# Attention's two ends overlapped with the feed-forward parts beside it, expert choice in two parts, and the scan head's squares reordered

### What does this kernel compute?

```python
x = x + 0.5 * _L0_ffn_ref(_layernorm(x))      # 1: experts: softmax, top 6 of 16, SwiGLU
x = x + _L0_attn_ref(_layernorm(x))           # 2: selective scan (conv, dt/B/C norms, softplus)
x = x + 0.5 * _L0_ffn_ref(_layernorm(x))      # 3: the same experts
x = x + 0.5 * _L1_ffn_ref(_layernorm(x))      # 4: feed-forward, 1024 wide
x = x + _L1_attn_ref(_layernorm(x))           # 5: causal attention, 16 heads of 16, ALiBi
x = x + 0.5 * _L1_ffn_ref(_layernorm(x))      # 6: feed-forward again
```

### Which lines change?

- Attention's weights, masks and biases are loaded as soon as stage 4 has split its own weights, and split at steps 12 to 14 of stage 4. The q and k rows of the first four head pairs of chunk 0 are projected at steps 15 and 16 and rounded at 16 and 17 (the helpers `project`, `rows_hi` and `rows_lo` become methods, with the same bodies). Attention then begins with its first scores and does q1, k1 and the values in between. Its buffers are laid out anew so that they don't overlap with stage 4's.
- At attention's end stage 6 takes over as stage 4 does: its first weight tiles are split in the last two units, its first gate and up products are issued before attention's last output product, and the norm of attention's last chunk is threaded through stage 6's first steps.
- `choose` is cut at the exponential: the maximum and the subtraction in one step, the rest in the next; the gates follow a step later.
- In the scan head ScalarE squares both projections first, and the second weighting moves behind both means; VectorE's order is changed to fit.

The diff, cut to its core:

```diff
-        over = red.unsqueeze(2).broadcast_to([P, t, NEXP])
-        if self.n == 1:
+        if part != 1:
+            over = red.unsqueeze(2).broadcast_to([P, t, NEXP])
             e.wait_ge(self.r_lg.sem, self.r_lg.at(1, c))
-        else:
-            e.wait_ge(self.r_lg.sem, self.r_lg.at(1, NCH - 1))
-        logits = bank[:, 0:t * NEXP].rearrange("p (j x) -> p j x", j=t)
-        step(e.tensor_reduce(red, logits, AX_X, ALU.max))
-        step(e.tensor_tensor(lg, logits, over, ALU.subtract))
+            logits = bank[:, 0:t * NEXP].rearrange("p (j x) -> p j x", j=t)
+            step(e.tensor_reduce(red, logits, AX_X, ALU.max))
+            step(e.tensor_tensor(lg, logits, over, ALU.subtract), wait=(part is None))
+        if part == 0:
+            return
+        e.wait_ge(self.r_v.sem, self.r_v.at(2, c))
...
-        if (g == 0 and c == 0 and self.handed) or (self.guest and j < 10):
+        if (g == 0 and c == 0 and self.handed) or (self.guest and j < 11):
             return self.before, NCH - 1, j
...
-    ACT_SLOTS = {3: 1, 4: 3, 6: 4, 7: 5, 9: 6}
+    PE_SLOTS = {2: 1, 3: 3, 5: 4, 6: 5, 9: 6}
+    ACT_SLOTS = {3: 1, 4: 3, 6: 4, 7: 5, 10: 6}
...
     def tensor(self, e):
-        if not self.guest:
...
             self.down(e, j)
+            if self.beside:
+                self.beside.beside_pe(e, j)
...
                 tail.act(e, c, self.ACT_SLOTS[t])
-            if self.hands and j == self.N - 2:
+            if self.beside:
+                self.beside.beside_act(e, j)
+            elif self.hands and j == self.N - 2:
                 self.next.early_hi(e, 0)
-        if self.hands:
+        if self.hands and not self.beside:
             self.next.early_hi(e, 1)
-        elif not self.lends:
+        elif not (self.hands or self.lends):
             self.tail.final(self.tail.act, e, self.next and self.next.lead_act)
...
-            if tt == 7 and self.guest:
-                tail.choose(e, tc, tail.bank())
-            if self.hands and j == self.N - 2:
+            if tt in (7, 8) and self.guest:
+                tail.choose(e, tc, tail.bank(), tt - 7)
+            if self.beside:
+                self.beside.beside_dve(e, j)
+            elif self.hands and j == self.N - 2:
                 self.next.early_lo(e, 0)
         self.take(e, NCH * self.NG - 1)
-        if self.hands:
+        if self.hands and not self.beside:
             self.next.early_lo(e, 1)
-        elif not self.lends:
+        elif not (self.hands or self.lends):
             self.tail.final(self.tail.dve, e, self.next and self.next.lead_dve)
...
     TURN = {4: 0, 8: 1, 12: 2, 16: 3}
-    GATES = {6: 0, 10: 1, 14: 2, 18: 3}
+    GATES = {7: 0, 11: 1, 15: 2, 19: 3}
...
-            t.choose(e, self.TURN[j], self.k.psum[:, 4, :])
+            t.choose(e, self.TURN[j], self.k.psum[:, 4, :], 0)
+        if j - 1 in self.TURN:
+            t.choose(e, self.TURN[j - 1], self.k.psum[:, 4, :], 1)
         if j in self.BLOCKS:
...
         e.wait_ge(self.s_one.sem, self.s_one.at(3))
         self.prev.freed(e)
         for it, bank in ((("h0", 0), 0), (("h1", 0), 1), (("v0", 0), None), (("h2", 0), 2), (("v1", 0), None),
-                         (("h3", 0), 3), (("v2", 0), None), (("v3", 0), None), (("xp0", 0), 5), (("ms0", 0), 2),
-                         (("xp1", 0), 6), (("ms1", 0), 3), (("dt0", 0), 5), (("dt1", 0), 6)):
+                         (("h3", 0), 3), (("v2", 0), None), (("v3", 0), None)):
             take(it, bank)
+        for i in range(2):
+            squares(0, i, 5 + i)
+        weighted(0, 0, 5)
+        for i in range(2):
+            take((f"ms{i}", 0), 2 + i)
+        weighted(0, 1, 6)
+        for i in range(2):
+            take((f"dt{i}", 0), 5 + i)
         log(0, 0)
         for q in range(2):
...
-        for i in range(2):
-            self.normed(e, 0, i)
+        self.normed(e, 0, 0)
+        tail.both(e, NCH - 1, 0)
+        self.normed(e, 0, 1)
         e.memset(ps[:, 0:4, :].rearrange("p b (s t) -> p (b s) t", s=2)[:, :, 0], 0.0).then_inc(self.s_zero.sem, 1)
         e.wait_ge(self.s_nm.sem, self.s_nm.at(2))
         e.tensor_copy(self.bc[0:2 * NST, 0, :], self.wt[1][:]).then_inc(self.s_bH.sem, 1)
         rows_lo(0)
-        for p in range(2):
-            tail.both(e, NCH - 1, p)
+        tail.both(e, NCH - 1, 1)
         self.first_steps(e)
         e.wait_ge(self.s_b0.sem, self.s_b0.at(1))
...
+        self.p0, self.p1 = new("p0", [P, 3, 4, P]), new("p1", [P, 3, 4, SEQ])
+        self.v = new("v", [P, 4, self.PAIRS, 3 * HD])
+        assert a.off <= k.arena + Glu.FFN_LOW
+        a.off = k.arena + Glu.FFN_LOW
         self.st = [new(f"stack{i}", [P, KB, 4, CHUNK], F32R) for i in range(2)]
-        self.pt = new("pT", [P, 2, 3, CHUNK])
-        self.stH = new("rows_hi", [P, 2, CHUNK], F32R)
-        assert a.off == k.arena + Glu.FFN_LOW
         W = KB * HID
...
     def sync(self, e):
         self.prev.prev.freed(e)
+        e.wait_ge(self.prev.s_wH.sem, self.prev.s_wH.at(FFN_TILES))
+        e.wait_ge(self.prev.s_wL.sem, self.prev.s_wL.at(FFN_TILES))
...
-        self.prev.freed(e)
         for kb in range(KB):
...
         e.wait_ge(self.s_load.sem, self.s_load.at(16 * self.LOADS))
-        e.memset(self.v[:], 0.0).then_inc(self.s_one.sem, 1)
         for c in range(NCH - 1):
             bias(c)
+        self.prev.freed(e)
+        e.memset(self.v[:], 0.0).then_inc(self.s_one.sem, 1)
         divide(0)
         for n in range(self.N):
...
-        if prior is None:
-            return
-        name, c = prior
+        name, c = self.prior[job]
...
+    def beside_pe(self, e, j):
+        if j == 15:
+            e.wait_ge(self.s_wl.sem, self.s_wl.at(1))
+            self.project(e, "q0", 0, 4)
+        if j == 16:
+            self.project(e, "k0", 0, 7)
+        if j == 18:
+            e.wait_ge(self.s_lo.sem, self.s_lo.at(2))
...
-        e.wait_ge(self.s_wl.sem, self.s_wl.at(1))
-        self.before.ready(e, NCH - 2)
+        e.wait_ge(self.s_fill.sem, self.s_fill.at(16 * 6 * KB))
+        scores(0)
+        self.project(e, "q1", 0, 3)
+        self.project(e, "k1", 0, 4)
+        scores(1)
         self.prev.taken(e, NCH - 1)
-        for i, name in enumerate(("q0", "k0", "q1", "k1")):
-            project(name, 0, i)
-        for p in range(2):
-            values(0, p, 4 + p)
-        e.wait_ge(self.s_fill.sem, self.s_fill.at(16 * 6 * KB))
-        e.wait_ge(self.s_lo.sem, self.s_lo.at(3))
-        scores(0)
-        scores(1)
+        values(0, 0, 5)
+        values(0, 1, self.BANK)
         for n in range(self.N):
             c, u = divmod(n, self.UNITS)
             if n + 2 < self.N:
                 scores(n + 2)
             job(c, u, 0)
+            if n == 0:
+                e.wait_ge(self.s_lo.sem, self.s_lo.at(4))
+                e.wait_ge(self.s_v.sem, self.s_v.at(1))
             turn(n)
             if n:
                 weigh(n - 1)
             job(c, u, 1)
         weigh(self.N - 1)
+        self.next.gu(e, 0)
         c = NCH - 1
         self.vacant(e, ("out1", c))
         output(c, 1)
-        self.tail.final(self.tail.pe, e)
-    def early_hi(self, e, n):
...
+    def beside_act(self, e, j):
+        if j == 12:
+            e.wait_ge(self.s_load.sem, self.s_load.at(16 * self.LOADS))
+            e.activation(self.wH[:, 0:W], self.raw[:, 0:W], ACT.Copy, scale=HD ** -0.5)
+        if j == 13:
+            e.activation(self.wH[:, W:], self.raw[:, W:], ACT.Copy).then_inc(self.s_wh.sem, 1)
+        if j == 16:
+            self.rows_hi(e, "q0", 0, 4)
+        if j == 17:
+            self.rows_hi(e, "k0", 0, 7)
...
+    def beside_dve(self, e, j):
+        if j == 13:
+            e.wait_ge(self.s_load.sem, self.s_load.at(16 * self.LOADS))
+            e.tensor_scalar(self.bqs[:], self.bq[:], HD ** -0.5, None, ALU.mult)
+            e.tensor_copy(self.mask[:], self.mraw[:])
+            e.tensor_copy(self.one[:], self.k.ident[:])
+            e.tensor_copy(self.fix[1][:], self.fix[0][:]).then_inc(self.s_fix.sem, 1)
+            e.wait_ge(self.s_fix.sem, self.s_fix.at(1))
+            e.tensor_tensor(self.fix[2][:], self.fix[0][:], self.fix[1][:].bitcast(F32),
+                            ALU.subtract).then_inc(self.s_fix.sem, 1)
+        if j == 14:
+            e.wait_ge(self.s_wh.sem, self.s_wh.at(1))
+            e.scalar_tensor_tensor(self.wL[:, 0:W], self.raw[:, 0:W], HD ** -0.5, self.wH[:, 0:W].bitcast(F32),
+                                   ALU.mult, ALU.subtract)
+            e.tensor_tensor(self.wL[:, W:], self.raw[:, W:], self.wH[:, W:].bitcast(F32),
+                            ALU.subtract).then_inc(self.s_wl.sem, 1)
+        if j == 16:
+            self.rows_lo(e, "q0", 0, 4)
+        if j == 17:
+            self.rows_lo(e, "k0", 0, 7)
...
-        e.wait_ge(self.s_wl.sem, self.s_wl.at(1))
         self.prev.freed(e)
-        for i, name in enumerate(("q0", "k0", "q1", "k1")):
-            rows_hi(name, 0, i)
-        for p in range(2):
```

(133 more changed lines are left out.)

30 lines of the change are left out of this document (removed).

### What does the profiler show before the change?

One profiled execution on the slowest core, in us unless ns is written; L12 is line 12 of the kernel. 1 busy time (PEld: TensorE's weight loads), 2 busy tenths in 40 slices (PEclk: granted clock), 3 DMA queues, 4 the chain that ended last, 5 costly groups with the idle time before them and its releaser, 6 DMA issues.

```text
span 2006.6 us, 26187 instructions
## 1 busy us (share of the span) xinstructions
PE 1839.1 (92%) x9417; PEld 1398.8 (70%) x9417; DVE 1371.1 (68%) x1867; ACT 936.4 (47%) x1776; POOL 577.5 (29%) x383
## 2 busy tenths in 40 slices
PE   7999899999796997998769999999999969998898
PEld 5888688887343543544337888888888856776787
DVE  6666756577899999899986556566674545665533
ACT  3432323333776675776424333233343327887322
POOL 1000604000577776786730000000000114554000
PEclk9999999999898998999899999999999987999899
DMA  4332253210221221123202223131130035552100
GB/s 187 87 94 65 83 154 114 64 62 18 69 74 59 63 69 53 63 67 99 72 24 87 67 86 101 64 103 63 64 102 1 1 85 102 113 111 52 41 13 22
DMA packets 84186, 146.39 MB, mean 73 GB/s; under 512 B 13848, under 2 KB 23704, under 8 KB 83544
## 3 DMA queue, kind: packets, MB, share of 16 engines
q1 hardware_dynamic: 84056, 144.72, 25.1%
HBM read 130.38 MB, written 14.29 MB: 72 GB/s over the span
## 4 chain that ended last, share of the span: by engine, by line
PE 72%; DVE 14%; issue 6%; ACT 5%; DMA 1%; SPq 1%; POOL 0%; DVEq 0%; ACTq 0%; POOLq 0%
PE psum L160 19%; PE psum L161 18%; PE psum L162 18%; DVE scan_state L1545 5%; PE psum L1379 5%; PE psum L1273 2%; PE psum L1908 2%; PE psum L1300 1%; DVE scan_state L1552 1%; PE psum L1359 1%; PE psum L1887 1%; DVE moe_hidden_lo L844 1%; ACT psum L1479 1%; ACT attn_p L2040 1%; PE psum L1925 1%
## 5 line engine op out<-in xcount | busy, mean ns | idle before, releaser
L1156 POOL TENSOR_TENSOR scan_state<-scan_delta_u,scan_B_rows 128x1024 f32<-128x1024 f32 x127 | 299.6, 2368 | 143.1 <-PE psum L1379 127.0
L160 PE MATMUL psum<-xnT_hi,moe_w_hi 128*128 128x512 f32 x800 | 318.2, 398 | 6.9 <-DVE xnT_lo L463 5.0
L161 PE MATMUL psum<-xnT_lo,moe_w_hi 128*128 128x512 f32 x800 | 315.8, 395 | 0.0
L162 PE MATMUL psum<-xnT_hi,moe_w_lo 128*128 128x512 f32 x800 | 313.4, 392 | 0.0
L773 ACT ACTIVATE moe_hidden<-psum 128x512 f32<-128x512 f32 x200 | 119.5, 598 | 374.7 <-PE psum L162 374.7
L1545 DVE TENSOR_TENSOR_SCAN scan_state<-psum,scan_state 128x1024 f32<-128x1024 f32 x128 | 292.2, 2283 | 2.3 <-ACT psum L1479 2.0
L821 DVE TENSOR_TENSOR moe_gated_up<-moe_gate_rows,psum 128x512 f32<-128x512 f32 x184 | 126.6, 688 | 211.7 <-PE psum L162 127.7
L1379 PE MATMUL psum<-scan_state,ident 128*128 128x512 f32 x512 | 255.9, 624 | 0.0
L160 PE MATMUL psum<-moe_w_hi,moe_hidden_hi 128*128 128x256 f32 x800 | 230.8, 288 | 18.3 <-DVE moe_hidden_lo L844 17.4
L411 POOL TENSOR_SCALAR rstd<-mean_var 128x2 f32<-128x2 f32 x48 | 10.6, 220 | 774.6 <-DVE mean_var L445 774.1
L162 PE MATMUL psum<-moe_w_hi,moe_hidden_lo 128*128 128x256 f32 x800 | 226.9, 284 | 0.0
(11 more groups left out here) (226 smaller groups left out, 3530.6 us busy)
## 6 DMA issues: line engine op xcount, KB each, us to landing
scan_B_rows<-scan_B SPq DMA_DIRECT2D x127, 256.0 KB, 3.1
moe_gate_rows<-gate_table SPq DMA_DIRECT2D x176, 128.0 KB, 3.0
moe_w_raw<-moe_pack SPq DMA_DIRECT2D x50, 384.0 KB, 3.9
attn_stack<-attn_rows SPq DMA_DIRECT2D x96, 128.0 KB, 5.6
moe_gate_rows<-gate_table SPq DMA_DIRECT2D x32, 224.0 KB, 3.1
ffn_w_raw<-ffn_pack SPq DMA_DIRECT2D x16, 384.0 KB, 3.8
moe_gate_rows<-gate_table SPq DMA_DIRECT2D x32, 160.0 KB, 2.6
moe_gate_rows<-gate_table SPq DMA_DIRECT2D x24, 192.0 KB, 2.9
```

What stands on the lines that cost most here:

```text
L160: e.matmul(out, wH, xH, start=start, stop=False)
L161: e.matmul(out, wH, xL, start=False, stop=False)
L162: return e.matmul(out, wL, xH, start=False, stop=stop)
L1156: e.tensor_tensor(self.st[q % self.NBUF][:], self.dtu[:, 2 * h:2 * h + 2, :], self.Bs[:, q % self.RING, :].unsqueeze(1).broadcast_to([P, 2 ...
```

### How fast was the old version?

| | |
|---|---|
| median of 3 runs | 2008.93 us (2002.93 to 2014.77) |
| the profiled execution | 2008.52 us, span 2006.6 us |
| PE, DVE, ACT, POOL busy | 92%, 68%, 47%, 29% |
| chain that ended last | PE 72%, DVE 14%, issue 6%, ACT 5% |
| PE granted clock, stretch 1630 to 1667 us (attention begins) | 0.64, PE busy 22.18 of 37 us |
| PE granted clock, stretch 1852 to 1870 us (attention ends) | 0.62, PE busy 11.08 of 18 us |
| PE granted clock, stretch 1667 to 1852 us (attention's units) | 0.97, PE busy 178.55 of 185 us |
| PE waits for VectorE's low part of the expert hidden values | 17.4 us in 11 waits |

### Did it help?

Change in run time: -1.5%.

The changed kernel took 1978.59 us (median of 4 runs, 1974.24 to 1983.14) against 2007.91 us for the kernel before it in the same runs: a ratio of 0.9849, 95% interval 0.9827 to 0.9871, or 29 us less. Its profiled execution spans 1976.9 us.

A forecast was written before the change was run, and what follows sets the result against it. TensorE was taken to bound the kernel except at the seams touched. Net gains of 20 (start), 9 (end), 1.5 (scan head) and 1 us (choice) gave 2008.9 - 31.5 = 1977 us, range 1968 to 1989.

The forecast's parts named there:

- The start: Attention's start: 21 us saved to the first transposes, 3 lost to products moved into stage 4, 2 gained there; net 20.
- the way to the first transposes: From stage 4's last product to attention's first transposes: about 16 us in place of 37, so 21 saved.
- the q0 and k0 products: Moved into stage 4, where TensorE has no room: they cost 3 us.
- the wait at its next-to-last step: Stage 4, step 30: taking the weight splits out removes a 2.83 us wait; 2 us counted as gained.
- the pessimistic case: Late second stacks and gate rows, hidden values delayed in stage 4: gives back 31 us plus 5, 2014 us; slower 0.02.
- the low granted clock at the seams: At the seams the change touches, TensorE stands still or runs at a low granted clock; no separate size given.
- The end: Attention's end into stage 6: 11 us saved at the gap, less 2 given back; net 9 us.
- The gap itself: From attention's last weighing to stage 6's second gate product: about 5.5 us in place of 16.4, 11 saved.
- what comes back: At attention's end: 2 us lost to the last chunk's transposes and VectorE's splits ahead of its last copy.
- The scan head: Second squares and weighting stand in ScalarE's way between 506.1 and 509.7 us; pulling them apart saves about 1.5 us.
- The choice in two parts: Split expert choice shortens a few VectorE stalls by 1 to 2 us; net 1 us gained.
- the gate rows' trip through memory: A later gate leaves its table's round trip nearly no slack; the split choice's 1 to 2 us become net 1.

### Why the prediction held as a whole, and where its terms missed

The forecast was 1977 us with a range of 1968 to 1989; 1978.6 us was measured.

**The main cause.** The time went at attention's start, where the first q and k rows no longer make their way through memory in front of an idle TensorE. With the start put back alone the kernel took 1997.6 us in place of 1978.6, 19.0 us of the 29, and the wait for the stacks was back with 10.6 us. From stage 4's last product to the first transposes it took 37.3 us before and 14.7 us after.

**The start: 20 us net was predicted, 19 to 22.6 us measured.** The prediction took 21 us off the way to the first transposes; the trace shows 22.6. Of these, 3.8 are the filling of the ramp with q1, k1 and the values, by a kernel that did those products first. Most of the other 18.8 are three things that stood ahead of the first scores: the wait for the stacks (10.25 us), the wait for the last rows of stage 4 (1.7) and the q0 and k0 products (4.9), which are in stage 4 now. The prediction had said that these products would cost 3 us in stage 4 and that the wait at its next-to-last step would give 2 back. The wait went, and from its first hidden value to its last product stage 4 took 140.1 us before and 140.3 after, so its steps were not delayed as the pessimistic case had feared; the products' cost alone was not measured (with the start put back, and the wait with it, the stage took 139.0 us).

The prediction named the low granted clock at the seams, but priced it in no term, and read the projections as 0.76 us a product, where only the first took that long; ten more took 0.47 to 0.63 and the others 0.39 to 0.40 us. Behind the long wait TensorE had a granted clock of 0.50 for 24.4 us, the lower of its two levels (1.2 of 2.4 GHz); in the changed kernel it was 0.88 on the way to the first transposes. With TensorE kept busy through the wait by 44 spare products, in the kernel before, the clock behind the wait was 0.79 and the kernel some 4 us faster (1 to 7). The Trainium skill, "TensorE: Matmul & The Clock Gate", section "What's actually happening", says that the array's clock is gated by how busy the engine has lately been; this trace agrees in direction, with 0.50 behind a wait of 10.25 us and 0.88 where the wait is gone.

**The end: 9 us was predicted, 2.5 to 4.6 us measured.** This is the term that missed most. The gap itself was sized well: from the last weighing to stage 6's second gate product 16.35 us became 4.7, 11.7 saved where the prediction had 11. But it allowed only 2 us for what comes back, and 7.4 us came back. In the last two units the splits of stage 6's first weights stand ahead of VectorE's copy of the turned weights, and TensorE waits 1.7 us for it, twice: from the transposes of the last unit but one to the last weighing, 8.75 us became 11.5. In stage 6 the stretch to its last product grew from 132.8 to 137.5 us: a wait of 2.30 us for the first hidden value, two groups of transposes of the threaded norm (0.6 us each in the trace), and a granted clock of 0.95 in place of 1.00 over the first 37 us. With the end put back, the time from the last unit but one to stage 6's last product was 157.8 us in place of 153.7, and the kernel took 1983.2 us: 4.2 us by that stretch (2.5 to 4.5 with three more profiles of the same end), 4.6 by medians whose runs spread over 9 us. Splitting four units earlier freed the last two units (8.8 us) and cost 3.8 us there instead: 1979.7 us in one run, no gain.

**The scan head: 1.5 us was predicted, 2.2 us or more measured.** From the first write of the convolution's input to the first scan it is 31.2 and 31.9 us in two profiles without the change, and 28.9 to 29.0 in six with it. ScalarE's first use of the step projection comes 19.1 us after that write, where it came 20.7 us after it: 1.6 us, about what the prediction took for it. No kernel put the scan head back alone.

**The choice in two parts: 1 us was predicted, nothing found.** With it undone the kernel took 1975.9 us. It takes 2.2 us off TensorE's waits in stage 1 and adds three waits of 0.8 us, since the later gates now share their step with the next chunk's logits. The prediction had looked for the price in the gate rows' trip through memory. That trip is late, too: VectorE waits for it 2.7 to 7.0 us in the five profiles with the split and never in the three without. But TensorE's waits right behind are 0.3 us at most, so the price that shows on TensorE is the other one, which the prediction did not have.

That the sum came within 2 us is in part luck: the start and the scan head gave some 3 us more than forecast, the end and the choice 6 less.

### What carries over to other kernels?

A value that goes out to memory and back belongs into the stage before, as soon as its inputs are there: look for the transfer behind which the first instruction of a stage waits, and count the ramp and the low clock behind the wait with it. When the end of one stage is threaded into the next, price what the work pushes aside there (here 7.4 of 11.7 us came back), above all where an operation is put ahead of a copy that TensorE needs. Before an operation is moved a step later, look at what else shares that step. And cut a stretch as close around a seam as it goes: the long ones here moved by 2 to 3 us in unchanged code.

### What did the runs show of the hardware that I had not expected?

- The low clock outlasts the wait that brought it on. Before, TensorE was busy for 21.4 of the 24.4 us behind a wait of 10.25 us, and had a granted clock of 0.50 all the while; in the 10 us after that it had 0.99. Useless products in the wait raised the 0.50 to 0.79 and made the kernel faster, ratio 0.9981 (0.9966 to 0.9995).
- It is not the same in each execution. In a kernel with the same start and a wait of 10.6 us, the granted clock in the 24.6 us behind it was 0.65. A long wait isn't needed either: with the stacks there at once but nothing to fill its gaps, none longer than 1.4 us, the ramp had 0.66.
- Five profiles of the changed code ahead of the scan reach its first write between 487.4 and 493.0 us, two of the code before at 485.0 and 489.0. The changed kernel's lead of 1.6 us there is inside that scatter, and the trace of one execution could not have told what the choice is worth. A stretch cut close around a seam repeats within 0.1 us (14.59 to 14.69 us from stage 4's last product to the first transposes, in four profiles); the 30 attention units ahead of the last two took 175.1 to 177.25 us in three profiles with the same code there.
